# V projected behind PV, X reloaded in halves, masks and turns regrouped in an attention and mixture-of-experts kernel

**Trace summary.** How to read it: one execution, slowest core, us unless ns; L and a number is a source line. 1 busy time by engine, 2 the same in 40 slices (tenths; PEclk the granted TensorE clock), 3 DMA queues, 4 the chain that set the end, 5 groups by cost and what they waited for, 6 DMA issues and landing times.

```text
span 1470.2 us, 51277 instructions
## 1 busy us (share of the span) xinstructions
PE 1169.6 (80%) x19964; PEld 842.1 (57%) x19964; DVE 916.1 (62%) x2167; ACT 718.7 (49%) x1497; POOL 618.2 (42%) x628
## 2 busy tenths in 40 slices
PE   4578888888888888888888888888888876699996
PEld 2456665666666656665666666666666654545452
DVE  6456666666666666666666666666666665456663
ACT  5444444444444444444444444444444442366764
POOL 3454444444444444444444444444444430303223
PEclk8889999999999999999999999999999987899997
DMA  4765555555555555555555555555555555000000
GB/s 108 198 137 133 132 127 124 129 132 126 122 131 131 132 132 132 132 131 132 123 131 127 131 115 131 121 131 125 132 128 130 121 132 117 17 1 15 7 14 22
DMA packets 117038, 165.06 MB, mean 112 GB/s; under 512 B 43792, under 2 KB 55056, under 8 KB 117008
## 3 DMA queue, kind: packets, MB, share of 16 engines
q1 hardware_dynamic: 117008, 164.67, 48.5%
HBM read 109.80 MB, written 21.23 MB: 89 GB/s over the span
## 4 chain that ended last, share of the span: by engine, by line
PE 54%; DVE 19%; issue 14%; ACT 7%; SPq 2%; DVEq 1%; DMA 1%; POOL 1%; ACTq 0%; POOLq 0%
PE ZB L587 18%; PE SPS L570 9%; DVE PTZ L868 9%; PE SPS L571 7%; PE ZB L595 7%; DVE SSB L927 4%; DVE PTZ L882 3%; ACT PRS L1218 2%; PE ZB L745 2%; ACT V L1223 2%; PE ZB L555 2%; PE SPS L737 1%; SPq L399 1%; PE ZB L729 1%; PE ZB L763 1%
## 5 line engine op out<-in xcount | busy, mean ns | idle before, releaser
L927 DVE CUSTOM_DVE_ANT_0 SSB<-SPS,MASK 128x640 f32<-128x640 f32 (+7 forms) x512 | 378.2, 747 | 433.5 <-PE SPS L571 392.6
L1218 ACT ACTIVATE PRL<-SSB,NM 128x640 f32<-128x640 f32 (+3 forms) x256 | 253.4, 990 | 346.8 <-DVE NM L927 346.8
L570 PE MATMUL SPS<-KHP,QS 128*128 (+2 forms) x768 | 366.7, 478 | 69.7 <-DVE NM L927 59.5
L587 PE MATMUL ZB<-PTZ,VR 32*64 32x256 f32 (+2 forms) x16384 | 341.4, 302 | 70.3 <-ACT V L1223 68.6
L587 PEld LDWEIGHTS ZB<-PTZ,VR 32*64 32x64 f32 x16384 | 270.0, 134 | 127.5 <-issue 103.4
L444 POOL TENSOR_TENSOR X<-X,OT 128x512 f32 (+1 forms) x64 | 81.7, 1277 | 472.6 <-ACT OT L1228 472.6
L571 PE MATMUL SPS<-KLP,QS 128*128 (+2 forms) x768 | 276.2, 367 | 0.0
L570 PEld LDWEIGHTS SPS<-KHP,QS 128*128 128x128 f32 x768 | 154.9, 202 | 197.0 <-issue 115.4
L868 DVE STREAM_TRANSPOSE PTZ<-PRL 128x640 f32<-128x640 f32 (+3 forms) x256 | 258.7, 1029 | 11.6 <-ACT PRL L1218 11.6
L1218 ACT ACTIVATE PRS<-SSB,NM 128x128 f32<-128x128 f32 (+3 forms) x256 | 142.3, 556 | 214.0 <-DVE NM L927 213.8
L595 PE MATMUL ZB<-WO,PTZ 128*128 (+1 forms) x512 | 104.4, 371 | 112.7 <-DVE PTZ L882 112.7
(11 more groups left out here) (158 smaller groups left out, 1004.2 us busy)
## 6 DMA issues: line engine op xcount, KB each, us to landing
VR<-v_scratch SPq DMA_DIRECT2D x256, 256.0 KB, 6.7
XTB<-xt_scratch SPq DMA_DIRECT2D x32, 512.0 KB, 4.6
KHP<-KHP SPq DMA_DIRECT2D x64, 256.0 KB, 6.2
KLP<-KLP SPq DMA_DIRECT2D x64, 256.0 KB, 6.5
v_scratch<-V SPq DMA_DIRECT2D x32, 512.0 KB, 5.4
RSB<-rcp_scratch SPq DMA_DIRECT2D x64, 256.0 KB, 3.9
WQK<-in_W_q SPq DMA_DIRECT2D x33, 64.0 KB, 3.0
WQK<-in_W_k SPq DMA_DIRECT2D x33, 64.0 KB, 2.7
```

The lines of the kernel that those rows point to most:

```text
L570: pe.matmul(SP_[n % 2][:, c0:c0 + wc], q, kh[:, c0:c0 + wc], start=True, stop=False)
L587: last = pe.matmul(ZB[h * DH:(h + 1) * DH, i, kt * TR:QT * TR], VR[rows, j, kt, h * DH:(h + 1) * DH], turned_block(h, kt, j, rows), start= ...
L927: v.tensor_tensor_reduce(out=SSB[n % 2][:, 0:w], in0=SP_[n % 2][:, 0:w], in1=MASK[:, S - w:S], scale=1.0, scalar=BIG, op0=ALU.add, op1=ALU ...
L1218: act.activation(exps_of(n), SSB[n % 2][:, 0:w], ACT.Exp, bias=NM[:, col:col + 1], scale=-1.0, accum_out=L[:, col:col + 1]).then_inc(exp_d ...
```

**Timings so far.**

| | before |
|---|---|
| time, median of 3 (lowest, highest) | 1473.57 us (1471.52, 1473.65) |
| time of the profiled execution | 1471.97 us |
| its span | 1470.2 us |
| mean granted clock of TensorE | 0.918 |
| TensorE matmuls busy | 1169.6 us (80%) |
| VectorE busy | 916.1 us (62%) |
| ScalarE busy | 718.7 us (49%) |
| GpSimd busy | 618.2 us (42%) |
| one step of the loop, 703 to 740: TensorE / VectorE / ScalarE / GpSimd busy | 29.81 / 24.08 / 18.07 / 17.46 us |
| V's projection, each of two groups of 8 matmul records | 1.05 us |
| copy of one Q and K bank (L1197) / of one V bank (L1223) | 0.76 / 0.58 us |
| mask of a unit (L927), 128 to 1024 columns | 0.25 to 1.22 us |
| exponential of a unit (L1218), 128 / 1024 columns, with its accumulator read | 0.57 / 1.34 us |
| reload of XTB, 512 KB, from issue to landing | 4.6 us, median |
| loads of VR, 256 KB each, from issue to landing | 6.7 us, median |

**Reference program.**

```python
x = x + attention(_layernorm(x))     # attention normalizes once more, with ln_w and ln_b
x = x + ffn(_layernorm(x))
...
q = jnp.einsum('bsd,hde->bshe', x, W_q) + b_q
k = jnp.einsum('bsd,hde->bshe', x, W_k) + b_k
v = jnp.einsum('bsd,hde->bshe', x, W_v) + b_v
scores = jnp.where(causal, jnp.einsum('bqhe,bkhe->bhqk', q, k) * scale, -jnp.inf)
z = jnp.einsum('bhqk,bkhe->bqhe', softmax(scores), v)
attn_out = jnp.einsum('bqhe,hed->bqd', z, W_o) + b_o
```

**Patch.**

- The four Q and K projections of the next step follow the first two units of scores, and V's two projections move behind PV, into the banks 2 and 3 of ZB once the division has read them.
- PV starts behind unit 4 of the scores instead of unit 5; its visits have other units between them, and units 13 and 14 stand between PV and V's projection.
- XTB is reloaded in two halves, each released by the V projection that read it last; the four loads of VR's first half are issued ahead of them and those of its second half behind them.
- VectorE masks two units beside each of the first two turned pairs, and divides directly behind the turns of units 8 and 9, ahead of mask 13.
- ScalarE copies in the new order.

```diff
--- before.py
+++ after.py
@@ -210,6 +210,7 @@
         xt_turned = sem("xt_turned"); xt_ready = sem("xt_ready"); bo_added = sem("bo_added")
         xt_stored = [sem(f"xt_stored{b}") for b in range(B)]
         staged = sem("staged")
+        x_staged = [sem(f"x_staged{c}") for c in range(2)]
         keys_spread = [sem(f"keys_spread{c}") for c in range(2)]
         qk_filled = sem("qk_filled"); qk_evac = sem("qk_evac")
         v_filled = sem("v_filled"); v_evac = sem("v_evac")
@@ -275,25 +276,28 @@
 
         def staged_count(it):
 
-            return it * (4 * DMA) + 2 * DMA
+            return it * (3 * DMA) + 2 * DMA
 
 
         FFN_LOADS = 27
 
+        def stage_x(sp, it, c):
+
+            part = bass.ds(((it // HP) % B) * S + c * CH, CH)
+            sp.wait_ge(v_filled, it * 2 + c - 1)
+            sp.nop(nofuse=True)
+            sp.dma_start(XTB[:, c * CH:(c + 1) * CH], xt_dram[:, part]).then_inc(x_staged[c], DMA)
+
         def stage(sp, it):
 
             pair = it % HP
-            b = (it // HP) % B
             if not (isinstance(it, int) and it == 0):
                 sp.wait_ge(qk_evac, it * 4)
-                sp.nop(nofuse=True)
-                sp.wait_ge(v_filled, it * 2)
                 sp.nop(nofuse=True)
             sp.dma_start(WQK[:, :, 0:DH], a["W_q"][bass.ds(pair * 2, 2), :, :].rearrange("h d e -> d h e")).then_inc(staged, DMA)
             sp.dma_start(WQK[:, :, DH:P], a["W_k"][bass.ds(pair * 2, 2), :, :].rearrange("h d e -> d h e")).then_inc(staged, DMA)
             if not (isinstance(it, int) and it == 0):
                 sp.dma_start(BQKS[:, :], BQK[:, bass.ds(pair * 2, 2)]).then_inc(staged, DMA)
-                sp.dma_start(XTB[:, :], xt_dram[:, bass.ds(b * S, S)]).then_inc(staged, DMA)
 
         def spread(sp, it, par, c):
 
@@ -306,16 +310,17 @@
             sp.wait_ge(v_evac, it * 2 + 2)
             sp.dma_start(v_dram[par], V[:, :, :].rearrange("p t c -> p (t c)")).then_inc(v_stored[par], DMA)
 
-        def spread_v(sp, it, half, par):
+        def spread_v(sp, it, half, par, c):
 
 
             sp.wait_ge(v_stored[par], (half + 1) * DMA)
             sp.nop(nofuse=True)
-            wait(sp, pv_done, it * QT)
+            if not (isinstance(it, int) and it == 0):
+                sp.wait_ge(pv_done, (it - 1) * QT + (c + 1) * TC)
             src = v_dram[par].rearrange("(j k) (t c) -> k j t c", k=TR, c=P)
-            for tiles, landed in ((slice(0, TC), v_early), (slice(TC, QT), v_late)):
-                for i in range(P // TR):
-                    sp.dma_start(VR[i * TR:(i + 1) * TR, :, tiles, :], src[:, :, tiles, :]).then_inc(landed, DMA)
+            tiles = slice(c * TC, (c + 1) * TC)
+            for i in range(P // TR):
+                sp.dma_start(VR[i * TR:(i + 1) * TR, :, tiles, :], src[:, :, tiles, :]).then_inc((v_early, v_late)[c], DMA)
 
         def spread_sums(sp, it):
 
@@ -355,6 +360,8 @@
             stage(sp, 1)
             for c in range(2):
                 spread(sp, 0, 0, c)
+            for c in range(2):
+                stage_x(sp, 1, c)
             for b in range(1, B):
                 store_xt(b)
             for b in range(1, B):
@@ -370,14 +377,21 @@
                     load_ffn()
                 else:
                     stage(sp, it + 2)
-                    store_v(sp, it + 1, 1 - par)
                     spread(sp, it + 1, 1 - par, 0)
                     spread(sp, it + 1, 1 - par, 1)
-                spread_v(sp, it, half, par)
+                spread_v(sp, it, half, par, 0)
+                if not last:
+                    stage_x(sp, it + 2, 0)
+                    stage_x(sp, it + 2, 1)
+                spread_v(sp, it, half, par, 1)
+                if not last:
+                    store_v(sp, it + 1, 1 - par)
 
             def load_ffn():
                 sp.wait_ge(v_filled, STEPS * 2)
                 sp.wait_ge(staged, staged_count(STEPS))
+                for c in range(2):
+                    sp.wait_ge(x_staged[c], STEPS * DMA)
                 sp.wait_ge(zeroed, 1)
                 col = lambda x: x.rearrange("(o p) -> p o", o=1)
                 n = 0
@@ -554,10 +568,10 @@
             h, c = s % 2, s // 2
             pe.matmul(bank, WQK[:, h, :], XTB[:, c * CH:(c + 1) * CH], start=True, stop=True).then_inc(qk_filled, 1)
 
-        def pe_v(pe, it, s):
+        def pe_v(pe, it, s, bank):
             for k in range(TC):
                 t = s * TC + k
-                last = pe.matmul(TB[s][:, k * P:(k + 1) * P], XTB[:, t * P:(t + 1) * P],
+                last = pe.matmul(bank[:, k * P:(k + 1) * P], XTB[:, t * P:(t + 1) * P],
                                  WV[:, bass.ds((it % HP) * 2, 2), :].rearrange("p h e -> p (h e)"), start=True, stop=True)
             last.then_inc(v_filled, 1)
 
@@ -599,7 +613,7 @@
         def pe_bias(pe):
 
             pe.wait_ge(wo_loaded, 3 * DMA)
-            pe.wait_ge(v_evac, 4)
+            pe.wait_ge(qk_evac, 8)
             for p in range(HP):
                 last = pe.matmul(TB[0][:, 0:D], BVT[:, p:p + 1].broadcast_to([P, P]), WO[:, p, :], start=(p == 0), stop=(p == HP - 1))
             last.then_inc(bias_filled, 1)
@@ -620,26 +634,35 @@
                     return
                 if s == 0:
                     pe.wait_ge(staged, staged_count(it + 1))
+                    pe.wait_ge(x_staged[0], (it + 1) * DMA)
+                    wait(pe, out_copied, it * 2 - 2)
+                    if first:
+                        pe.wait_ge(v_evac, 2)
+                if s == 2:
+                    pe.wait_ge(x_staged[1], (it + 1) * DMA)
                     pe.wait_ge(v_evac, it * 2 + 2)
-                    wait(pe, out_copied, it * 2 - 2)
-                if s == 2 and first:
-                    pe.wait_ge(xt_ready, 2 * B)
+                    if first:
+                        pe.wait_ge(xt_ready, 2 * B)
                 pe_qk(pe, it + 1, s, ZB[:, s, :])
 
             def v_of(s):
-                if not last:
-                    pe.wait_ge(qk_evac, it * 4 + 5 + s)
-                    pe_v(pe, it + 1, s)
+                if last:
+                    return
+                if first:
+                    pe.wait_ge(qk_evac, 8)
+                else:
+                    pe.wait_ge(zn_done, it * 2)
+                pe_v(pe, it + 1, s, ZB[:, 2 + s, :])
 
             def values(*blocks):
                 if first:
                     return
                 if blocks[0] == 0:
-                    if not last:
+                    if last:
+                        pe.wait_ge(out_copied, it * 2 - 2)
+                        pe.wait_ge(v_evac, it * 2 + 2)
+                    else:
                         pe.wait_ge(qk_evac, it * 4 + 8)
-                        pe.wait_ge(v_evac, it * 2 + 4)
-                    elif last:
-                        pe.wait_ge(out_copied, it * 2 - 2)
                 pe_values(pe, it - 1, *blocks)
 
             def out_of(g):
@@ -648,36 +671,32 @@
 
             scores(0)
             qk(0)
+            qk(1)
             scores(1)
-            qk(1)
             if first:
                 turn_norm(pe, B - 1)
-            scores(2)
             qk(2)
-            scores(3)
             qk(3)
-            scores(4)
-            v_of(0)
-            scores(5)
-            v_of(1)
+            scores(2, 3, 4)
             values(0)
-            scores(6)
+            scores(5, 6, 7)
             values(1)
-            scores(7)
+            scores(8, 9)
             values(2)
-            scores(8)
+            scores(10)
             values(3)
-            scores(9)
+            scores(11)
             values(4, 5)
-            scores(10)
+            scores(12)
             values(6, 7)
-            scores(11)
             if first:
                 pe_bias(pe)
+            scores(13, 14)
+            v_of(0)
             out_of(0)
-            scores(12)
+            v_of(1)
             out_of(1)
-            scores(13, 14, 15)
+            scores(15)
 
 
         def pe_norm_turn(pe, k):
@@ -776,8 +795,8 @@
             turn_norm(pe, 1)
             turn_norm(pe, 2)
             pe.wait_ge(wv_loaded, DMA)
-            pe_v(pe, 0, 0)
-            pe_v(pe, 0, 1)
+            pe_v(pe, 0, 0, TB[0])
+            pe_v(pe, 0, 1, TB[1])
             pe.wait_ge(qk_evac, 4)
             pe.wait_ge(k_rounded, 4)
             pe.wait_ge(xt_ready, 2 * B - 2)
@@ -970,39 +989,38 @@
             stats(1)
             stats(2)
             mask(6)
+            mask(7)
             turn(0, 1)
             stats(3)
-            mask(7)
+            mask(8)
+            mask(9)
             turn(2, 3)
             stats(4)
-            mask(8)
+            mask(10)
             turn(4, 5)
             stats(5)
-            mask(9)
+            mask(11)
             turn(6, 7)
             stats(6)
-            mask(10)
-            turn(8, 9, 10)
-            mask(11)
+            if first:
+                dve_bias(v)
+            mask(12)
```

(44 more changed lines are left out.)

**Outcome.** Change in run time: -13.9%.

| | before | after |
|---|---|---|
| time, median of 4 (lowest, highest) | 1473.61 us (1471.52, 1474.94) | 1268.77 us (1267.23, 1270.38) |
| span of the profiled execution | 1470.2 us | 1265.5 us |
| mean granted clock of TensorE | 0.918 | 0.967 |
| TensorE matmuls busy | 1169.6 us (80%) | 1107.4 us (88%) |
| first division (of step 0, made in step 1) starts at | 104.96 us | 93.18 us |

The ratio is 0.8611, 95% interval 0.8596 to 0.8626. Of the 204.7 us between the spans, 187.6 lie in those 29 steps (1088.37 - 900.81), 11.8 ahead of them (104.96 - 93.18), and the rest, about 5, behind them.

A forecast was written before the change was run, and what follows sets the result against it. Three hand-offs on TensorE's path bound the kernel, afterwards ScalarE's copies and exponentials; 5.2 us a step by durations, taken as 4.2 over 30 steps, plus 2 at the ends: 128 us less, 1345 us, 8 in 10 between 1310 and 1400.

The forecast's parts named there:

- What bounds the kernel: No engine fills the 37.0 us step (TensorE has 29.81 us of records); three hand-offs on TensorE's path bound it.
- The terms of one step: From the last long exponential to the next: 3.3 us less, 2.9 more, 4.8 less; together 5.2 less by durations alone.
- 3.3 us less ahead of PV: Last long exponential's end to PV: 7.8 us before; four copies and two exponentials on ScalarE leave about 4.4.
- 2.9 more from PV's start to its end: Between PV's start and its end three units of scores are added, about 2.9 us more.
- 4.8 less behind it: Behind PV, scores 15, its mask and exponential end after about 10.6 us instead of 15.4.
- every hand-off counts: ScalarE bounds, VectorE under one us behind, so the forecast took 4.2 us a step where durations gave 5.2.
- The step it read: One attention step of the kernel before, 702.51 to 739.50, 37.0 us; the gain was counted for 30 steps.
- The clock: Behind the wait for the division, the clock is granted at 0.58 for 4.10 us, about 1.7 us lost.
- The ends: Outside the 30 loop steps, 2 us gained in all.
- V's part: Ahead of PV, V's projection and its copies go; TensorE waited 2.21 us there for the copies.
- The strongest way to slower: X's halves landing over 9 us after release make each step wait longer than it gained: 1485 us; slower had chance 0.05.

**Why the prediction was right in direction and wrong in size.**

The prediction gave 1345 us, 1310 to 1400, and the kernel took 1268.77. The main cause of the outcome: the change shortens the two long waits of TensorE in every step, and with them goes the low clock that followed. The first, behind PV for the sums' division, fell from 3.35 to 0.72 us and was the larger: with scores 13 and 14 moved back behind the output projection and all else of the change kept, the kernel took 1467.6 us, nearly as much as before, and the kernel before with nothing changed but two units of scores (12 and 13) put ahead of the output took 1376.64 against 1475.11 us. The earlier division has its part in this wait: put later again, it made the wait 2.60 us and the kernel 1361.5 us. The second wait, 2.21 us ahead of PV, fell to between 0.6 and 1.7 us because ScalarE copies Q and K ahead of its exponentials: with the copies spread among them again it was 2.93 us, and the kernel took 1362.91 us. Over the loop a step fell from 37.53 to 31.06 us.

Point by point:

- What bounds the kernel. The prediction said that no engine fills a step and that hand-offs on TensorE's path do. That was right: TensorE's idle time fell from 7.3 to 2.7 us a step, while the other three engines' busy times stayed.
- The terms of one step. It added 3.3 us less ahead of PV (from the last long exponential on), 2.9 more from PV's start to its end, 4.8 less behind it: 5.2 less. The same pieces read after, with the exponential's accumulator read counted to it, are 4.24 instead of 7.8 (3.5 less), 16.35 from PV's start to its end instead of 13.86 (2.5 more), and 10.1 instead of 15.4 (5.3 less): 6.3 less. Each was somewhat cautious, in the same direction; together 1.1 us a step, about 33 us in 30 steps.
- The step that failed most was its last: from 5.2 it went to 4.2 us a step, because "every hand-off counts". No row stood behind that 1.0, and in the step read afterwards TensorE has no other wait over 0.5 us, so nothing had taken the place of the two. It cost 30 us of the error; with the 5.2 kept the sum would have been about 1315 us. The 30, the 33 of the three terms and about 15 at the ends (below) add up to about the 76 us between forecast and result.
- The step it read was a cheap one. It took 37.0 us and 30 repetitions. The mean step before was 37.53, since in one step of four PV's first visit took 3.4 instead of 1.99 us behind the same wait of 2.2 us, and in another the output projection took 0.7 us more behind the division. The changed kernel has little of that. So the mean gain is 6.5 us a step, where the two steps read side by side give 6.3.
- The clock. The prediction gave its fall 1.7 us a step, behind the division only. TensorE's busy time for the same records fell by 2.2 us a step (30.28 to 28.09), as the clock was also low at times behind the wait ahead of PV. The Trainium skill, page "TensorE: Matmul & The Clock Gate", section "HAM oscillation — how this bites in real kernels", describes a loop in which each pass waits for data and then computes at half clock again, so that the cost recurs every pass. The traces here agree: with X reloaded in one transfer TensorE waited for it in every step of the loop, in one of them 3.38 us, and then ran at a granted 0.50.
- The ends. It allowed 2 us; the start alone gave 11.8, and the part behind the loop about 5, whose cause was not looked for. Before, the spread of the first keys stood in SyncE's in-order queue behind the reload of X, which waits for V's projection, and the first scores waited 9.79 us for it. The diff moved that reload behind the keys, and the prediction did not follow it. This is read from the two traces (first scores at 44.85 and at 34.76 us); it was not tried alone.
- V's part. The prediction named V's projection and copies as what goes from ahead of PV. With V put back there, and the rest kept, the kernel took 1285.58 us and 0.43 us more a step. V there makes PV start 1.1 us later, and 0.3 of it come back behind PV. What counted most ahead of PV was the order of the copies of Q and K, 3.1 us a step.
- The strongest way to slower, X's halves landing late, did not come about: a half landed in 2.9 us (median). It was a real danger all the same: with one transfer of 512 KB behind both of V's projections the kernel took 1395.13 us, 126 more.

The parts do not add. Undone one at a time, the two units of scores ahead of V's projection, the halves of X, the copies' order and the early division give back 199, 126, 94 and 93 us, far more in sum than the 205 gained. In each of these kernels a wait of some 2.6 us or more came back at one place of TensorE's list, with slow matmuls behind it. What stays open is how much the two masks beside each early PV visit bring; they were not tried alone.

**What to carry to other kernels.**

Where an engine waits in the same place of every step, look for work that is ready and can stand between the producer and that wait, before making the producer faster: here two units of scores moved across the output projection were worth about half of the gain on their own. A wait of TensorE in a loop has to be priced with the slow matmuls behind it, over several steps, not over the one that was looked at. And a term that the rows carry is not to be cut by a margin that no row carries; the uncertainty belongs into the range.

**What the runs showed of the hardware.**

- The same wait was followed by a low clock in some steps and not in others. After the same 2.2 us ahead of PV, PV's first visit took 1.99 us in some steps and 3.3 to 3.6 us in others: in 7 of 29 steps of the kernel before, and in 13 of 29 with scores 12 and 13 moved ahead of the output. After waits of 2.93 us there (copies of Q and K spread again) it was slow in 28 of 29 steps. After 1.7 us it was slow once in nine such waits of the changed kernel, but in all six of the kernel with the later division, where a wait of 2.60 us had gone ahead of it in the same step. After 0.87 us, with V ahead of PV again, it was never slow. So the length of the last wait alone did not decide it.
- Two small delays made more than one and a half times their length: the copies' order added 1.7 us of waiting and 3.1 us a step, the later division 1.9 and 3.1.
- In the kernel before TensorE was busy 80% of the span, and the granted clock was still 0.58 in the 4.1 us behind the wait for the division. So its busy share of the whole span did not show these stretches.
- Loads of the same size landed sooner with less issued just ahead of them: KHP's 256 KB took 6.2 us in the median before, behind 512 KB of X and 512 KB of V, and 3.7 after, where neither stands there, while the mean rate rose from 112 to 130 GB/s. With V's store alone put back there it was 4.3 us.
